# Routing weights spread over the partitions by transfers from a DRAM scratch instead of by TensorE

### Which function is being tuned?

```python
router_probs = softmax(x @ gate_weight.T)
router_top_value, router_indices = top_k(router_probs, 8)
routing_weights = router_top_value / sum(router_top_value)
...                       # secondary experts are moved to similar primary ones
combine = sum(one_hot(rerouted_indices, E) * routing_weights[..., None], axis=1)
def expert_step(y, params):
    wgu, wd, cw = params
    g, u = split(x @ wgu.T, 2, axis=-1)
    h = silu(g) * u
    return y + h @ wd.T * cw[:, None]
x = layernorm(x + y)
```

### What does the change do?

The coefficients stay fp32: they are transposed, copied to SBUF (32 x 512), stored by SyncE to a DRAM scratch, and read back with each row repeated over the partitions of its expert. Each chunk holds rows of two experts, so it takes two transfers, 256 KB in all, into one of three SBUF buffers. SyncE issues those of the first three chunks, and ScalarE those of chunk k + 3 behind its cast of chunk k. The selection matrix, the weighting matmuls and the split into bf16 parts go away. `LAG` goes from 16 to 18, the `coefficients` step from the plan's step 15 to 16.

```diff
@@ -66,13 +66,14 @@
 GU_RING, D_RING = 4, 3
 NSTAGE = 3
 EPS = 1e-5
-LAG = 16
+LAG = 18
 DLAG = LAG + 3
 NB = LAG + 2
 NH = 4
 NHF = 3
 NPR = 6
 AHEAD = 6
+NCW = 3
 
 RB = 3
 V_AT = 9
@@ -230,7 +231,7 @@
     plan = attention_plan()
     plan.append(("route", "logits"))
     k = len(EARLY_PIECES)
-    routes = {6: "nearest", 7: "similar", LAG - 1: "coefficients"}
+    routes = {6: "nearest", 7: "similar", LAG - 2: "coefficients"}
     for i in range(CHUNKS + DLAG):
         if i < CHUNKS:
             plan += [(step, AHEAD + i) for step in ("gate", "tanh", "multiply")]
@@ -275,7 +276,7 @@
         wo, gate = sb("wo", [P, KC, D]), sb("gate", [P, KC, E])
         simb, iota, rankw = sb("simb", [P, P]), sb("iota", [P, E]), sb("rankw", [P, SEL])
         ones, half_pow, spare = sb("ones", [P, P]), sb("half_pow", [P, SLOTS]), sb("spare", [P, SLOTS])
-        sel = sb("sel", [PARTS * E, CHUNKS * P], BF16)
+        cwb = [sb(f"cwb{r}", [P, NTOK]) for r in range(NCW)]
 
         ot = [sb(f"ot{r}", [P, HA, HS, P]) for r in range(2)]
         rsum, attn = [[sb(f"{what}{r}", shape) for r in range(2)] for what, shape in (("rsum", [P, HA * HS, STRIPS]), ("attn", [P, D]))]
@@ -346,7 +347,7 @@
         fbank = lambda j: ring[0] if j == LAST else misc
         buf = lambda tiles, j: tiles[j == LAST]
 
-        y_ps, cwb = [ring[n // 2][:, (n % 2) * D:(n % 2 + 1) * D] for n in range(SLOTS)], [pv, misc]
+        y_ps = [ring[n // 2][:, (n % 2) * D:(n % 2 + 1) * D] for n in range(SLOTS)]
 
         q_ps = [[scored[0][:, 0:QSPAN], scored[1][:, 0:QSPAN]], [pv[:, 0:QSPAN], misc[:, 0:QSPAN]]]
         kv_ps = [bank[0:SROWS + HD, 0:KSPAN] for bank in (scored[2], ring[2])]
@@ -432,6 +433,15 @@
 
             dst = qs[row * HD:(row + 1) * HD, a * HH:(a + 1) * HH, i * QSPAN:(i + 1) * QSPAN]
             engine.dma_start(dst, qp[i][a][:, Q_PART[row]]).then_inc((high_rows if row < HIGH else low_rows)[i][a], 16)
+
+        def broadcast(engine, k):
+
+            row, stop = k * P, (k + 1) * P
+            while row < stop:
+                e = row // FF
+                end = min((e + 1) * FF, stop)
+                engine.dma_start(cwb[k % NCW][row - k * P:end - k * P], weights_d[e:e + 1].to_broadcast([end - row, NTOK])).then_inc(cwb_loaded[k % NCW], 16)
+                row = end
 
         with nc.Block() as block:
 
@@ -470,9 +480,17 @@
                     sp.dma_start(simb[E * s:E * s + E, E * s:E * s + E], sim).then_inc(sim_loaded, 16)
                 for n in range(3, len(CHAINS)):
                     maxima_rows(n)
-                for k in range(len(EARLY_PIECES), len(PIECES)):
-                    cut_done(sp, k - NSTAGE)
-                    fetch(sp, k)
+
+                for kind, *step in PLAN:
+                    if kind == "cut" and step[1] != "ACT" and len(EARLY_PIECES) <= step[0] + NSTAGE < len(PIECES):
+                        cut_done(sp, step[0])
+                        fetch(sp, step[0] + NSTAGE)
+                    elif kind == "route" and step[0] == "coefficients":
+                        sp.wait_ge(cwT_ready, 1)
+                        sp.dma_start(weights_d, cwT[:]).then_inc(weights_stored, 16)
+                        sp.wait_ge(weights_stored, 16)
+                        for k in range(NCW):
+                            broadcast(sp, k)
                 for j in range(SLOTS):
                     sp.wait_ge(ob_ready, j + 1)
                     sp.dma_start(out_d[slot(ORDER[j]), :], ob[:, j]).then_inc(out_stored, 16)
@@ -638,8 +656,8 @@
                             pe.wait_ge(sim_ready, 1)
                             last = nc.tensor.matmul(misc[:, slot(g)], ohT[:, g], simb[:], start=True, stop=True)
                         if step == "coefficients":
-                            pe.wait_ge(cwp_ready, 1)
-                            last = nc.tensor.matmul(misc[0:PARTS * E, slot(g)], cwp[:, g], identb[:], start=True, stop=True)
+                            pe.wait_ge(cw_ready, 1)
+                            last = nc.tensor.transpose(misc[0:E, slot(g)], cw[:, g], ident[:])
                     last.then_inc(misc_ready, 1)
 
                 def passes(dst, lhs, rhs, chunks, first=True, stop=True):
@@ -667,15 +685,6 @@
                                                (q % GU_RING) * GUW + (what * KC + c) * QF + (jj + 1) * P)
                         passes(dst[:, t0:t1], lambda a, c: wg[a][:, cols(c)], lambda b, c: xr[b][:, c, t0:t1],
                                range(KC)).then_inc(done, 1)
-
-                def weigh(k):
-
-                    if k == 0:
-                        pe.wait_ge(cwT_ready, 1)
-                        pe.wait_ge(sel_loaded, 16)
-                    if k >= 2:
-                        pe.wait_ge(h_done, k - 1)
-                    nc.tensor.matmul(cwb[k % 2][:], sel[:, k * P:(k + 1) * P], cwT[:], start=True, stop=True).then_inc(cwb_done, 1)
 
                 def down(k, slots):
 
@@ -783,7 +790,7 @@
                     if step == "similar":
                         nc.scalar.copy(simrow[:].rearrange("p g s e -> p (g s e)"), misc[:]).then_inc(simrow_ready, 1)
                     if step == "coefficients":
-                        nc.scalar.copy(cwT[:], misc[0:PARTS * E, :]).then_inc(cwT_ready, 1)
+                        nc.scalar.copy(cwT[:], misc[0:E, :]).then_inc(cwT_ready, 1)
 
                 def tanh(n):
                     _, t0, t1 = JOBS[n]
@@ -797,6 +804,8 @@
                     if k >= NH:
                         act.wait_ge(d_done, k - NH + 1)
                     nc.scalar.copy(hr[k % NH][0][:], hf[k % NHF][:]).then_inc(hhi_done, 1)
+                    if k + NCW < CHUNKS:
+                        broadcast(act, k + NCW)
 
                 def cut(k):
 
@@ -989,20 +998,7 @@
                     nc.vector.tensor_tensor(coef[:, :, 0:SEL], added[:], w8[:, :, 0:SEL], ALU.add).then_inc(coef_ready, 1)
                     yield
                     dve.wait_ge(prod2_ready, 1)
-                    k = link(nc.vector.reduce_sum(cw[:], prod2[:].rearrange("p (g k) e -> p g e k", g=G), AX.X))
-                    yield
-                    then(k)
-
-                    k = link(nc.vector.tensor_copy(cwp[:, :, 0:E], cw[:]))
-                    yield
-                    then(k)
-                    k = link(nc.vector.tensor_tensor(cwr[:], cw[:], cwp[:, :, 0:E], ALU.subtract))
-                    yield
-                    then(k)
-                    k = link(nc.vector.tensor_copy(cwp[:, :, E:2 * E], cwr[:]))
-                    yield
-                    then(k)
-                    nc.vector.tensor_tensor(cwp[:, :, 2 * E:3 * E], cwr[:], cwp[:, :, E:2 * E], ALU.subtract).then_inc(cwp_ready, 1)
+                    nc.vector.reduce_sum(cw[:], prod2.rearrange("p (g k) e -> p g e k", g=G), AX.X).then_inc(cw_ready, 1)
 
                 steps = routing()
 
@@ -1024,11 +1020,12 @@
                     route_on(share - share // 2)
 
                 def weigh(k):
-                    dve.wait_ge(cwb_done, k + 1)
+                    rows = 2 * 16
+                    dve.wait_ge(cwb_loaded[k % NCW], rows * (k // NCW + 1))
                     dve.wait_ge(bb_done, JOB_OF[k] + 1)
                     if k >= NHF:
                         low_done(dve, k - NHF)
-                    nc.vector.tensor_tensor(hf[k % NHF][:], bb[k % NB][:], cwb[k % 2][:], ALU.mult).then_inc(h_done, 1)
+                    nc.vector.tensor_tensor(hf[k % NHF][:], bb[k % NB][:], cwb[k % NCW][:], ALU.mult).then_inc(h_done, 1)
 
                 def chunk_low(k):
 
@@ -1164,8 +1161,6 @@
                 for kind, *step in PLAN:
                     if kind == "cut" and step[1] == "POOL":
                         cut(step[0])
-                        if step[0] == len(EARLY_PIECES) - 1:
-                            pool.dma_start(sel[:], sel_d).then_inc(sel_loaded, 16)
                     elif kind == "split":
                         split(*step)
                     elif kind == "finish" and step[2] == "POOL":
@@ -1265,8 +1258,9 @@
 def build_program(shapes):
     nc = bass.Bass("TRN2", target_bir_lowering=False)
     args = [nc.dram_tensor(f"in_{k}", shapes[k], F32, kind="ExternalInput").ap() for k in INPUTS]
+    weights = nc.dram_tensor("weights", (E, NTOK), F32, kind="Internal").ap()
     out = nc.dram_tensor("out", (NTOK, D), F32, kind="ExternalOutput").ap()
-    block_program(nc, *args, out)
+    block_program(nc, *args, weights, out)
     return nc
 
 
```

More of the change, by code:

```diff
@@ L263, in block_program @@
 def block_program(nc, xT, xo, pack_d, Wo, gateT, guT, dT, sim, ident_d, iota_d, rankw_d, krow_d, qrow_d,
-                  signs_d, sel_d, out_d):
+                  signs_d, weights_d, out_d):
     with ExitStack() as ctx:
@@ L286, in block_program @@
         xr = [sb(f"xr{i}", [P, KC, NTOK], F32R) for i in range(2)]
-        cwT = sb("cwT", [PARTS * E, NTOK], BF16)
+        cwT = sb("cwT", [E, NTOK])
         with ExitStack() as early:
@@ L334, in block_program @@
```

(18 more changed lines are left out.)

### What did one profiled run look like?

One profiled execution on the slowest core, in us unless ns is written; L12 is line 12 of the kernel. 1 busy time (PEld: TensorE's weight loads), 2 busy tenths in 40 slices (PEclk: granted clock), 3 DMA queues, 4 the chain that ended last, 5 costly groups with the idle time before them and its releaser, 6 DMA issues.

```text
span 235.7 us, 5735 instructions; the slowest of 8 cores (229.8 to 235.7 us)
## 1 busy us (share of the span) xinstructions
PE 208.3 (88%) x1684; PEld 153.6 (65%) x1684; DVE 155.7 (66%) x309; ACT 103.4 (44%) x197; POOL 86.8 (37%) x109
## 2 busy tenths in 40 slices
PE   6649679999999999898799799997999999999950
PEld 5426435565553445457699588885778879899940
DVE  0143889998989796002748928988456366989854
ACT  2123226559687556892233343332232344445300
POOL 0464554457747502000000529853223332354022
PEclk9976999999999999999999999889999999999995
DMA  5499926341412060500000400625000002200002
GB/s 91 112 144 152 209 79 201 84 131 22 131 63 70 1 104 3 201 3 3 3 3 0 118 18 0 185 83 135 3 0 0 6 0 67 71 0 0 3 0 90
DMA packets 8549, 15.24 MB, mean 65 GB/s; under 512 B 2253, under 2 KB 5453, under 8 KB 8520
## 3 DMA queue, kind: packets, MB, share of 16 engines
q1 hardware_dynamic: 6376, 8.44, 14.7%
q0 software_dynamic: 2000, 6.05, 11.8%
q10 hardware_dynamic: 144, 0.38, 0.8%
HBM read 13.53 MB, written 0.52 MB: 60 GB/s over the span
## 4 chain that ended last, share of the span: by engine, by line
PE 72%; DMA 9%; DVE 8%; issue 6%; ACT 2%; POOL 1%; POOLq 0%; DVEq 0%; ACTq 0%; SPq 0%
PE ring L649 19%; PE scored L649 16%; PE ring L530 8%; PE pv L579 8%; DMA xt<-in_xT 6%; PE scored L555 6%; DMA vstack<-vT 2%; PE misc L618 1%; PE misc L678 1%; PE pv L678 1%; PE ring L492 1%; PE ring L534 1%; PE misc L505 1%; PE pv L489 1%; DVE oh L950 1%
## 5 line engine op out<-in xcount | busy, mean ns | idle before, releaser
L649 PE MATMUL scored<-xr,wg 128*128 128x512 f32 (+1 forms) x270 | 55.5, 356 | 0.4 <-issue 0.4
L873 DVE TENSOR_REDUCE mx<-ring 128x1 f32<-128x512 f32 (+1 forms) x80 | 51.2, 683 | 4.5 <-PE ring L534 2.0
L649 PEld LDWEIGHTS scored<-xr,wg 128*128 128x128 f32 x270 | 43.7, 190 | 7.5 <-issue 0.9
L753 ACT ACTIVATE pr<-scored 128x512 f32<-128x512 f32 x72 | 39.7, 599 | 18.0 <-PE scored L555 8.9
L649 PE MATMUL ring<-wd,hr 128*128 128x256 f32 x288 | 39.6, 295 | 0.1
L649 PEld LDWEIGHTS ring<-wd,hr 128*128 128x128 f32 x288 | 37.3, 190 | 0.9 <-issue 0.4
L1128 POOL TENSOR_TENSOR wg<-stage,wg 128x768 fp32r<-128x768 f32 x16 | 29.2, 1833 | 16.4 <-ACT wg L807 16.2
L530 PE MATMUL ring<-ks,qs 104*128 104x512 bf16 (+1 forms) x96 | 30.1, 344 | 3.6 <-ACT vT L812 1.9
L1017 DVE SCALAR_TENSOR_TENSOR ga<-th,scored 128x512 f32<-128x512 f32 (+1 forms) x30 | 17.3, 577 | 20.6 <-ACT th L793 20.4
L799 ACT CAST hr<-hf 128x512 fp32r<-128x512 f32 x24 | 14.9, 620 | 32.4 <-DVE hf L1031 23.6
L793 ACT ACTIVATE th<-scored 128x512 f32<-128x512 f32 (+1 forms) x30 | 15.4, 512 | 27.5 <-PE scored L649 27.4
(11 more groups left out here) (166 smaller groups left out, 244.1 us busy)
## 6 DMA issues: line engine op xcount, KB each, us to landing
stage<-in_guT POOLq DMA_DIRECT2D x8, 384.0 KB, 3.8
stage<-in_guT SPq DMA_DIRECT2D x8, 384.0 KB, 3.6
stage<-in_dT SPq DMA_DIRECT2D x5, 384.0 KB, 3.3
stage<-in_dT POOLq DMA_DIRECT2D x3, 384.0 KB, 3.5
xt<-in_xT SPq DMA_DIRECT2D x2, 512.0 KB, 7.3
qs<-qp SPq DMA_DIRECT2D x12, 64.0 KB, 6.5
qs<-qp POOLq DMA_DIRECT2D x12, 64.0 KB, 6.4
sel<-in_sel POOLq DMA_DIRECT2D x1, 576.0 KB, 6.2
```

The costliest lines, as they stand in the source:

```text
L649: last = nc.tensor.matmul(dst, lhs(a, c), rhs(b, c), start=(first and i == 0), stop=(stop and i == len(pairs) - 1))
L753: nc.scalar.activation(pr[x % NPR][:], scored[x % RB][:], ACT.Exp, scale=SCALE).then_inc(exp_done, 1)
L873: nc.vector.tensor_reduce(dst, bank[:, 0:len(unit) * keys].rearrange("p (n k) -> p n k", k=keys), AX.X, ALU.max).then_inc(ring_free, 1)
```

### What were the times without the change?

| what | value |
|---|---|
| median time of 3 runs | 238.94 us |
| profiled execution: time, span of its slowest core | 237.22 us, 235.7 us |
| spans of the 8 cores | 229.8 to 235.7 us |
| TensorE busy, share of the span | 208.3 us, 88% |
| VectorE busy | 155.7 us, 66% |
| ScalarE busy | 103.4 us, 44% |
| GpSimd busy | 86.8 us, 37% |
| TensorE busy from 160 to 170 us | 8.76 us of 10 |
| TensorE's wait for the last bf16 part of the coefficients (L642 for L1005) | 1.0 us |
| TensorE busy from 170 to 220 us | 49.87 us of 50 |
| load of the selection matrix | 576 KB, 6.2 us to land |

### What was predicted before the run?

TensorE was taken as the limit from about 164 us to the end: 5.5 us of weighting matmuls and 1.0 us of waiting saved gave 232.4 us; 1.2 us lost to the buffer loop made it 233.6 us, range 230.5 to 239.5.

### Faster or slower?

Slower: a run takes 2.2% more time than it did.

The changed kernel takes 243.19 us (median of 4 runs, 242.07 to 243.34) beside 238.58 us for the kernel before (median of 4); the ratio is 1.0223 (95% interval 1.0165 to 1.0281). It is slower, and the time lies beyond the range that was given.

What follows compares the result with a forecast made beforehand.

Steps and rivals of the forecast that it cites:

- The gain on TensorE: On TensorE from about 164 us to the end: 24 weighting matmuls of 0.23 us go, 5.5 us saved.
- the turn of the loop: Tail transfers over three buffers: weighting, cast, 256 KB transfer, issue and wake-up, 4.4 us for three chunks, 1.48 us each.
- The loss: Over 21 chunks of tail: 1.48 us a chunk in the loop against TensorE's 1.42, 1.2 us lost.
- The landing: In the buffer loop: a 256 KB transfer estimated to land in 2.6 to 3.0 us, counted as 2.8.
- issue and wake-up: In the buffer loop: 0.2 us a turn for issuing the transfer and waking the waiting engine.
- The rival that came true: In the tail: spreads landing after 4.2 us, 1.95 us a chunk, 11 us lost, 243.5 us; slower had chance 0.13.
- VectorE near its limit: In the tail: VectorE needs 1.2 us a chunk against TensorE's 1.42, more where GpSimd's cuts slow it, unpriced.
- The wait for the coefficients: TensorE's 1.0 us wait for VectorE's coefficient split, ending at 163.2 us, should vanish as the transposes come one chunk later.
- The store and the first spreads: Before the tail: the store and first spread have two chunks of gate work to hide in.

### Why was the prediction wrong?

**The main cause.** The changed kernel is slower because the transfers of the weights form a loop over only three buffers: one turn of it, from cast to cast, took 5.85 us (29.25 us over five turns on the slowest core), 1.95 us a chunk, where TensorE needed 1.65 us before and 1.42 us without its weighting matmuls. With six buffers instead of three and nothing else changed, VectorE's wait for transfers fell from 11.6 to 0.9 us, and the ratio to the kernel before from 1.0223 to 0.9998.

**The gain on TensorE.** The prediction said that 24 weighting matmuls of 0.23 us, 5.5 us, leave a stretch where TensorE is the limit. The size was right: with the three hindrances below taken away (six buffers, SyncE issuing, GpSimd's cuts in the tail made short, which leaves the low part of the last down weights out), 18 chunks of down work took 25.81 us, 1.43 us each, without a gap. The ratio was then 0.9688 (0.9548 to 0.9829), of which about 1% comes with `LAG` 18 alone (0.9888). As changed, TensorE wasn't the limit, and taking 5.5 us of its work away brought 10.2 us of waiting.

**The term that failed: the turn of the loop.** The prediction saw the loop and put a turn at 4.4 us. It measured 5.85 us, in the mean of five turns: 1.10 us from the weighting to its cast, 0.37 us for the first of the chunk's two issues, 4.15 us from the second issue to its landing (3.83, 4.54, 4.19, 4.50 and 3.71 us), and 0.23 us until the next weighting. The loss was priced at 1.2 us; TensorE waited 6.7 us behind the loop. The landing, put at 2.8 us, is 1.35 of the 1.41 us that were missing in a turn. The other errors nearly cancel: the cast started 1.10 us behind the weighting's start instead of 0.82, and issue and wake-up took 0.60 us instead of 0.2, while the cast's own 0.62 us was counted and isn't in the loop, since the issue runs beside the cast. The landing had been placed between a 128 KB store (1.8 us) and a 384 KB load (3.3 us), as if it grew with the bytes. It does not much: the spreads landed in 3.3 us for 64 KB, 3.6 for 128 KB and 3.9 for 192 KB. The nearest row in kind was the load; a store was no fair lower end. Even with 3.3 us the turn would have come out at 4.9 us, so no row of the kernel before gave the whole landing, and what makes it so long was not separated. The Trainium skill's page "DMA: Bandwidth & Descriptors", section "Anatomy of one DMA — SWDGE (gpsimd) path", splits a transfer issued by GpSimd into a fixed part, mostly the wait for the receipt of the write, and a part by bytes. These were issued by another engine, but the trace agrees in kind: 3.3 us at 64 KB, 0.6 us more for three times the bytes.

**The rival that came true.** The prediction named a landing of 4.2 us as the way to 243.5 us, and gave slower a chance of 0.13. Measured were 4.15 us on the chain and 243.19 us. The mechanism was seen; its landing time was taken for the unlikely case. That the two times agree so well is partly luck: the rival let the loop alone lose 11 us over 21 chunks against 6.5 us won. In the run TensorE waited 6.7 us behind the loop and 3.5 us behind ScalarE's issues, which the rival didn't have, and the 1.0 us for the coefficients was not won.

**ScalarE's issues.** They were priced within 0.2 us for issue and wake-up. One took 0.45 us in the median, two a chunk, and ScalarE's next tanh or cast came behind them. At the change from gate to down work this made TensorE wait 3.5 us for GpSimd's low parts. With SyncE issuing and three buffers as before, this wait fell to 0.2 us, and the ratio to 1.0108 (0.9986 to 1.023). VectorE still waited 9.5 us for transfers there, in part because SyncE's order put loads that wait for GpSimd ahead of them.

**VectorE near its limit.** The prediction counted 1.2 us a chunk, and put no price on "more where GpSimd's cuts slow it". With six buffers and SyncE issuing, this set the time: VectorE was busy 10.00 us of 10, and three chunks took 5.27 us (low parts at 201.27, 206.54 and 211.82 us), 1.76 us a chunk. The change moved the weighting's second operand from PSUM to SBUF. A weighting that meets a cut on GpSimd (the operation that forms the low part of the down weights) takes 2.34 us with both operands in SBUF. In the kernel before with `LAG` alone moved to 18, where one operand is in PSUM, it takes 0.69 us beside a cut; there the low part behind it is drawn out instead, but only to 1.27 us. The Trainium skill's page "SBUF — State Buffer", section "Who interferes with whom", says that a VectorE instruction with two SBUF inputs contends with a GpSimd instruction that reads SBUF, and that the port pair they share is an exclusive lock. The trace agrees: the cut ran from 204.20 to 206.08 us, and the weighting that started at 204.28 ended at 206.62. With the cuts made short, no weighting took over 0.69 us.

**The wait for the coefficients.** It should have vanished, 1.0 us. It came back in another place: TensorE was busy 8.80 us of the 10 from 160 to 170 us, against 8.76 before. GpSimd's product for the coefficients is placed at `LAG` - 4 in the plan, so `LAG` 18 moved it from step 12 to 14, behind a cut of 1.84 us; VectorE, whose own order hadn't moved, waited 3.1 us for it, and TensorE 1.2 us for VectorE. With the product back at step 12 (in the kernel with six buffers and SyncE issuing) TensorE was busy 10.00 us of these 10.

**What held.** The store and the first spreads did hide behind the gate work: no weighting waited for a transfer before 195 us. And moving `LAG` from 16 to 18 costs nothing: that alone gave a ratio of 0.9888 (0.98 to 0.9975). In the profiled executions this gain goes with TensorE's granted clock from 145 to 160 us, 0.83 to 0.90 on the eight cores of the kernel before and 1.00 with `LAG` 18, a term that the prediction didn't have; why is not shown.

**What stays open.** What sets the landing of a spread, and why it differs between cores, was not tested. The third cost was shown with six buffers and SyncE issuing; how much of it stands in the changed kernel itself, where VectorE's longest weighting was 1.23 us on the slowest core and up to 2.14 us on another, was not separated.

### What carries over to other kernels?

A ring of buffers that is refilled when one comes free is a loop: its period is the use, the issue and the whole landing time, over the number of buffers, and it has to be below the pace of the engine that is to be the limit; take the landing from a row of the same kind (a load from DRAM, in the stretch where it will run), not in proportion to the bytes, and leave room above it: here that row said 3.3 us and the loop saw 4.15. Before an operand is moved from PSUM to SBUF, look at what GpSimd does in that stretch, and before a transfer is given to an engine, at what stands behind the issue in its order. A constant that shifts one step of a static plan shifts all that is written in terms of it.

### What did the runs show of the hardware?

- A transfer that repeats one 2 KB row of DRAM over up to 96 partitions landed in 2.0 to 5.2 us on the slowest core, median 3.7, while a 128 KB store took 1.7 us.
- The landing differed between cores of one execution: median 2.9 us on core 3 and 3.7 us on core 4, with VectorE waiting 5.8 and 11.6 us. With SyncE issuing instead, in another execution, the medians of the eight cores were 2.8 to 3.0 us; why they are shorter is not shown.
- An issue on ScalarE's queue took 0.31 to 1.26 us (42 of them, median 0.45).
- VectorE's 0.68 us operation with both operands in SBUF took up to 2.34 us when GpSimd's 1.9 us operation had started just before it; with one operand in PSUM it took 0.69 us beside a GpSimd operation of 2.18 us.
- TensorE's granted clock from 145 to 160 us, with TensorE busy throughout on the slowest core, was 0.90 there in the kernel before and 1.00 in the one with `LAG` 18 alone.
